# Base rows on ScalarE and GpSimd, three ranking groups and more warming products in a vision tower

### Which function is being tuned?

```python
# x: layer-normed h, (32, 37, 256);  s = 37, k = int(0.125 * s) = 4, kc = k - 1 = 3
weights = (x @ router_w)[..., 0] + router_b[0]
topv, topi = jax.lax.top_k(weights, k)
sel_mask = (weights > topv[:, -1][:, None])
sel_idx = jnp.sort(topi[:, :kc], axis=1)          # 3 tokens of each image
x_sel = x[bidx, sel_idx]
...                                               # rmsnorm, rope attention, wo, gelu feed-forward on x_sel
proc = x2 * w_sel[..., None]
out = jnp.zeros_like(x).at[bidx, sel_idx].set(proc)
return out + x * (1.0 - sel_mask)[..., None]      # h is this + h: h + x * flag are the "base rows"
```

### What does the change do?

The ranking groups are (0, 4), (4, 8) and (8, 11) instead of four, and the flags of all groups are computed in the sweep (before, those of the last group inside the routed block). A base row is made in two operations: ScalarE writes x * flag into one of five buffers (`base_part`), and GpSimd adds it to h (`base_row`); tiles 0 to 5 in the sweep, tiles 6 to 10 behind it, on GpSimd after the first power of the routed block's norm. Before, VectorE did two of the eleven ahead of the routed block's rope and three behind its attention, the others in the sweep or right after it. `pT_` of the first attention issues three warming products for tiles 0, 1, 2, 9 and 10 and waits for the probabilities after them, and the warming ahead of the last gathers grows from 4 to 10 products.

```diff
-ROUTED = ((0, 3), (3, 6), (6, 9), (9, T))
+ROUTED = ((0, 4), (4, 8), (8, T))
...
+        part9 = cut(arena_a, at, [R, 5, D])
...
# GpSimd
+            def base_row(t):
+
+                pool.wait_ge(s["part"], t + 1)
+                g.tensor_tensor(h[:, t, :], h[:, t, :], part9[:, t % 5, :], ALU.add).then_inc(s["base"], 1)
+
             sweep(...
-                  (lambda t: add_row(t, BP, "xn2", "hb2"), AT_QKV + 3))
+                  (lambda t: add_row(t, BP, "xn2", "hb2"), AT_QKV + 3), (base_row, AT_ROUTE + 8, 6))
...
                 g.tensor_tensor(t_sc[:, 3 + 4 * i:4 + 4 * i], t_sc[:, 2 + 4 * i:3 + 4 * i], mhalf[0:W3, :],
                                 ALU.pow).then_inc(s["sc"], 1)
+                if i == 0:
+                    for t in range(6, T):
+                        base_row(t)
...
# VectorE
-            def base_row(t):
-
-                k = next(k for k, (a, b) in enumerate(ROUTED) if a <= t < b)
-                dve.wait_ge(s["flag"], 3 * (k + 1))
-                v.scalar_tensor_tensor(h[:, t, :], xa[:, t, 0:D], flag9[:, t:t + 1], h[:, t, :], ALU.mult,
-                                       ALU.add).then_inc(s["base"], 1)
-
...
-                  (whole(token_weights), AT_ROUTE + 1), (whole(rank9), AT_ROUTE + 2), (whole(flags), AT_ROUTE + 4, ROUTED[-1][0]), (base_row, AT_ROUTE + 7, ROUTED[2][0]),
+                  (whole(token_weights), AT_ROUTE + 1), (whole(rank9), AT_ROUTE + 2), (whole(flags), AT_ROUTE + 4),
...
-            for t in range(ROUTED[2][0], T - 3):
-                base_row(t)
             dve.wait_ge(s["t_sin"], 2)
...
-            flags(len(ROUTED) - 1)
-            for t in range(T - 3, T):
-                base_row(t)
             dve.wait_ge(s["t_v"], 2)
...
# ScalarE
+            def base_part(t):
+
+                k = next(k for k, (a, b) in enumerate(ROUTED) if a <= t < b)
+                act.wait_ge(s["flag"], 3 * (k + 1))
+                if t >= 5:
+                    act.wait_ge(s["base"], t - 4)
+                a.activation(part9[:, t % 5, :], xa[:, t, 0:D], ACT.Copy, scale=flag9[:, t:t + 1]).then_inc(s["part"], 1)
+
             sweep(...
-                  (lambda t: outT(t, oT7, 1, 7, 2 * RP, "pv7", "op7", "oT7"), AT_ATT1 + 4), (qk7, AT_QKV + 3))
+                  (lambda t: outT(t, oT7, 1, 7, 2 * RP, "pv7", "op7", "oT7"), AT_ATT1 + 4), (qk7, AT_QKV + 3),
+                  (base_part, AT_ROUTE + 8, 6))
             a.activation(gam[:, 0:1], mhalf[:], ACT.Sin)
+            for t in range(6, T):
+                base_part(t)
             act.wait_ge(s["t_T"], 1)
...
# TensorE
-            def pT_(t, pr, w, bank, on, free, name, before):
+            def pT_(t, pr, w, bank, on, free, name, before, warm=()):
 
-                pe.wait_ge(s[on], t + 1)
                 if t == 0:
                     for done, n in before:
                         pe.wait_ge(s[done], n)
                 if t >= 1:
                     pe.wait_ge(s[free], t)
+                if t in warm:
+                    keep_warm(3, bank)
+                pe.wait_ge(s[on], t + 1)
...
-                  (lambda t: pT_(t, pr0, 2 * KK, 4, "pn0", "PT0", "pt0", (("xT2", T), ("hid", T))), AT_ATT0 + 4),
+                  (lambda t: pT_(t, pr0, 2 * KK, 4, "pn0", "PT0", "pt0", (("xT2", T), ("hid", T)), (0, 1, 2, 9, 10)), AT_ATT0 + 4),
...
-                  (pv7, AT_ATT1 + 4), (tq, AT_QKV + 3), (lambda n: keep_warm((4, 0, 6)[n]), AT_ROUTE + T, 3),
+                  (pv7, AT_ATT1 + 4), (tq, AT_QKV + 3), (lambda n: keep_warm((10, 0, 6)[n]), AT_ROUTE + T, 3),
```

More of the change, by code:

```diff
@@ L264, in vit_tower @@
             qm7 kb vm7 S7 smx7 ex7 sum7 pn7 pt7 PT7 pv7 oT7 op7 h7
-            rw tw G9 rank9 acc flag base aug t_row t_base t_scat
+            rw tw G9 rank9 acc flag part base aug t_row t_base t_scat
             tv sc t_ang t_sin t_hn t_T t_hnT t_next t_qkv t_v t_rot t_sub
```

### What does the profiler show before the change?

The page is one execution under the profiler, slowest core; times in us unless marked ns, Lnnn a source line. Parts: engine busy times, 40 slices in busy tenths (PEclk is TensorE's granted clock), DMA queues, the critical chain, the costliest instruction groups (busy, mean ns, idle before and its releaser), DMA issues.

```text
span 334.5 us, 7475 instructions
## 1 busy us (share of the span) xinstructions
PE 306.2 (92%) x2685; PEld 250.2 (75%) x2685; DVE 236.4 (71%) x640; ACT 156.2 (47%) x421; POOL 176.1 (53%) x285
## 2 busy tenths in 40 slices
PE   8999998999898997989999999999999979868985
PEld 8787888887676666879988565677777867747863
DVE  2999699488958687847775456756666798887930
ACT  3236766323442546835554454665666663430230
POOL 0598877455665356614453434786766657620021
PEclk9999999699999999999999999999999989998999
DMA  7999300100000300000000012011111111081010
GB/s 229 301 323 268 125 3 2 43 1 2 0 2 2 126 2 3 0 2 1 3 0 2 15 46 71 25 40 39 32 44 40 42 46 29 16 292 29 27 38 24
DMA packets 16985, 19.53 MB, mean 58 GB/s; under 512 B 4457, under 2 KB 14151, under 8 KB 16950
## 3 DMA queue, kind: packets, MB, share of 16 engines
q1 hardware_dynamic: 16854, 18.87, 19.3%
q0 software_dynamic: 96, 0.20, 0.2%
HBM read 16.48 MB, written 2.56 MB: 57 GB/s over the span
## 4 chain that ended last, share of the span: by engine, by line
PE 55%; DVE 21%; POOL 10%; issue 6%; ACT 3%; DMA 2%; SPq 1%; DVEq 0%; POOLq 0%; ACTq 0%
PE ps L1450 6%; PE ps L1421 5%; PE ps L1478 5%; PE ps L1378 4%; PE ps L1407 3%; PE ps L1350 3%; PE ps L1496 3%; PE ps L1453 3%; PE ps L1173 3%; POOL rs L489 3%; PE ps L1302 2%; DMA cst<-in_consts 2%; PE ps L1519 2%; PE ps L1231 2%; POOL arena_a L581 2%
## 5 line engine op out<-in xcount | busy, mean ns | idle before, releaser
L488 POOL TENSOR_SCALAR rs<-mv 111x1 f32<-111x1 f32 x66 | 17.9, 271 | 78.7 <-DVE mv L627 64.5
L489 POOL TENSOR_TENSOR rs<-rs,mhalf 111x1 f32<-111x1 f32 x66 | 39.9, 605 | 5.5
L1231 PE MATMUL ps<-folded,arena_a 128*111 128x256 f32 x132 | 30.3, 379 | 0.0
L803 DVE TENSOR_TENSOR arena_a<-ps,cst 111x512 f32<-111x512 f32 x11 | 7.6, 691 | 28.5 <-PE ps L1453 28.5
L558 POOL TENSOR_TENSOR h<-h,row 111x256 f32<-111x256 f32 x33 | 26.5, 805 | 0.0
L581 POOL TENSOR_TENSOR arena_a<-arena_a 111x512 f32<-111x512 f32 x11 | 13.9, 1267 | 23.6 <-DVE arena_a L806 23.6
L1231 PEld LDWEIGHTS ps<-folded,arena_a 128*111 128x111 f32 x132 | 22.3, 176 | 4.4
L1179 PE MATMUL ps<-ones 128*128 128x128 f32 x156 | 24.2, 319 | 1.0 <-POOL ones L506 1.0
L1407 PE MATMUL ps<-xhi,w1q 128*128 128x224 f32 (+1 forms) x96 | 22.8, 283 | 2.2 <-ACT hhi L1096 1.7
L774 DVE TENSOR_TENSOR h<-ps,h 111x256 f32<-111x256 f32 x33 | 13.8, 418 | 15.5 <-PE ps L1421 7.6
L1179 PEld LDWEIGHTS ps<-ones 128*128 128x128 f32 x156 | 23.4, 233 | 1.6 <-POOL ones L506 1.0
(11 more groups left out here) (239 smaller groups left out, 830.4 us busy)
## 6 DMA issues: line engine op xcount, KB each, us to landing
arena_a<-in_patches SPq DMA_DIRECT2D x10, 336.0 KB, 8.7
wide<-v_hbm SPq DMA_DIRECT2D x22, 96.0 KB
v_hbm<-v SPq DMA_DIRECT2D x11, 96.0 KB, 1.7
wide<-in_W1T SPq DMA_DIRECT2D x1, 1024.0 KB, 10.8
wide<-in_W2T SPq DMA_DIRECT2D x1, 1024.0 KB, 14.5
wide<-in_w1f SPq DMA_DIRECT2D x1, 1024.0 KB, 5.6
wide<-in_w2f SPq DMA_DIRECT2D x1, 1024.0 KB, 8.1
out<-h SPq DMA_DIRECT2D x10, 96.0 KB
```

The lines of the kernel that those rows point to most:

```text
L488: l(g.tensor_scalar(rs[:, t, 0:1], mv[:, t, 1:2], LN_EPS, None, ALU.add))
L489: l(g.tensor_tensor(rs[:, t, 1:2], rs[:, t, 0:1], mhalf[0:R, :], ALU.pow), shift)
L1231: last = m_.matmul(ps[0:R, 2 + t % 2, 0:D], pT[:, t % 2, c, 0:R], gW[:, c, :], start=(c == 0), stop=(c == PC - 1))
```

### What were the times without the change?

| | |
|---|---|
| median of 3 runs | 333.78 us (332.96 to 335.44) |
| the profiled execution's own time | 336.38 us |
| its span in the profile | 334.5 us |
| busy: TensorE, VectorE, ScalarE, GpSimd | 306.2, 236.4, 156.2, 176.1 us |
| mean granted TensorE clock | 0.98 |
| granted clock from 60 to 65 us, 270 to 275 us, 275 to 280 us, 300 to 305 us | 0.50, 0.82, 0.84, 0.66 |
| granted clock from 65 to 150 us (first attention within it) | 1.00 in each stretch of 5 us |
| share of the chain that ended last: TensorE, VectorE, GpSimd | 55%, 21%, 10% |

### Did it help?

New time over old: 1.0287, so slower.

The changed kernel takes 344.59 us (median of 10 runs, 342.04 to 346.15) where the kernel before takes 334.75 us: 1.0287 times as long, with a 95% interval of 1.0249 to 1.0325. The change makes the kernel slower by about 9.8 us. The span of the profiled execution grew from 334.5 to 342.9 us.

A forecast was written before the change was run, and what follows sets the result against it. In the last 45 us TensorE bounds until the last tile's projection, then a serial chain of ranking, gather and routed block; -1.2 - 0.9 - 0.9 + 1.2 = -1.8 us gives 332.0 us, between 329.8 and 334.4 us.

The forecast's parts named there:

- the regrouping and the way behind it: Last 45 us: second gather moved behind the last projection, -1.2 us; projection to end of last gather, -0.9 us.
- the base rows on ScalarE and GpSimd: Two base rows leave VectorE's chain in the routed block, -0.9 us; one GpSimd collision in the last ranking, +1.2 us.
- A collision with GpSimd costs VectorE 1.2 us, once, in the last ranking: Last ranking: GpSimd's eleven added rows slow one VectorE operation, as 1.51 us beside GpSimd against 0.28 us without; +1.2 us.
- strongest way to slower: Additions behind the first power collide with norm and angles too: four times 1.2 us against 3.0 us gain, 335.7 us.
- Two base rows leave VectorE's chain in the routed block: -0.9 us: Routed block: two base rows, 0.88 us, no longer stand on VectorE's chain; -0.9 us.
- TensorE sets the pace until the last tile's projection, so moving the second gather behind it gives -1.2 us: Ahead of the last projection: the 1.84 us second gather leaves, the first gather grows by 0.6 us; -1.2 us.
- The way from the last projection to the end of the last gather shrinks from 10.2 to 9.3 us: Behind the last projection: warming, four-tile gather, group sum, eight VectorE operations, three-tile gather; -0.9 us if warming holds the clock.
- The warming at the first attention gives nothing, either way: First attention: the added products fill waits at a clock that is full already; no gain or loss.

### Why was the prediction wrong?

The forecast was 332.0 us, 1.8 us faster than before, in a range of 329.8 to 334.4 us. The kernel takes 344.59 us against 334.75 us. The main cause of the slowdown is the placement of five GpSimd additions of base rows right behind the first power of the routed block's norm: with these five moved ahead of the power, and nothing else changed, the kernel took 339.48 us, so 5.1 of the 9.8 us came back. The second cause is the regrouping: three groups of four, four and three tiles, alone in the kernel before, took 339.26 us, 4.4 us more than its 334.84 us. By parts, the forecast gave the regrouping and the way behind it -2.1 us, and the base rows on ScalarE and GpSimd -0.9 + 1.2 = +0.3 us; measured alone the regrouping cost 4.4 us, and the moved base rows, without regrouping or warming, some 6.3 us (341.72 us, ratio 1.0189). Both parts failed.

Point by point:

- *A collision with GpSimd costs VectorE 1.2 us, once, in the last ranking.* The mechanism was right, size and place were wrong. The forecast took one GpSimd operation as the unit of waiting. In the profile the norm product waits for five of them in a row: 3.15 us instead of 0.48 us, beside 3.01 us of additions without a gap. The last ranking was hardly touched (its summing operation took 0.60 us instead of 0.28 us). This is the first step that failed: a term of 1.2 us, where 5.1 us came back when the additions moved. In the two profiles 2.7 us of that is the wait, and 2.3 us are TensorE's slower q, k, v products behind it, for which the sum had no term. The forecast had the collision with the norm only in its strongest way to slower, as four collisions of 1.2 us (335.7 us; its rounded terms add up to 335.6).
- *Two base rows leave VectorE's chain in the routed block: -0.9 us.* They left it, and nothing came of it: VectorE then waited for TensorE's q, k, v products, which took 5.10 us at the lower clock; from the start of the norm product to VectorE's first operation on them it was 6.3 us, before 3.2 us. With the additions moved the products took 2.83 us and that way 2.5 us, so that 0.7 of the 0.9 us came.
- *TensorE sets the pace until the last tile's projection, so moving the second gather behind it gives -1.2 us.* This is the second step that failed. With the three groups alone in the kernel before, the first ranking came one turn later on VectorE, ahead of tile 6's residual, and TensorE was idle for 3.52 us there, then ran below its full clock. The forecast looked at the gathers, which are TensorE's part of a group, and not at when the ranking of a larger first group can begin or what stands behind it on VectorE. With groups of three, four and four that wait was absent from the trace, the way from the first tile's residual behind the causal attention to the last tile's took 63.2 us instead of 69.2 us, and the ratio was 1.0061 instead of 1.0147 for four, four and three (the five additions ahead of the power in both); the intervals just touch.
- *The way from the last projection to the end of the last gather shrinks from 10.2 to 9.3 us.* It grew, to 13.5 us (295.68 to 309.22 us), and the path was another one. The sum had ten warming products and the gather of four tiles on it; they were done at 300.15 us, and TensorE then stood idle for 1.85 us. It waited for VectorE: the second ranking had held the last residual back to 297.29 us, and that tile's norm and token weights, for which the sum has no term, ended at 301.94 us. The last gather then took 3.65 us instead of 1.84 us, at a granted clock of 0.50 from 305 to 310 us: ten warming products did not hold the clock up in that execution. The clock is not all of it. With the three groups alone the granted clock was 1.00 along this way, and it still took 11.8 us.
- *The warming at the first attention gives nothing, either way.* Right, as far as the sum goes: all the added warming alone took 334.55 us against 334.84 us, ratio 0.9993.

Not every operation of VectorE waits beside GpSimd, and not every one waits for a whole run. The norm product reads two tensors from SBUF and waited 2.7 us, for all five additions; a residual that reads one of its operands from PSUM took its usual 0.42 us while GpSimd was busy from 281.65 to 282.83 us. The Trainium skill, page "GPSIMD Engine Reference", section "Key points", says that GpSimd shares its SBUF interfaces with VectorE and contends with instructions that have two SBUF inputs or run in a two-port mode. The trace agrees on these two operations, 3.15 us for the one and 0.42 us for the other. In the kernel with four groups and the additions ahead of the power, though, other operations waited only for the addition in progress among the same five: the sum of squares ahead of the norm, which reads SBUF alone, took 0.84 us instead of 0.42 us, and two small operations on one tensor in SBUF took 0.56 us each instead of 0.17 us: about 0.4 us of waiting each, less than one addition. Why the norm product waited for all five, and these did not, no run here shows.

After the wait TensorE's clock was low: it was busy for 2.04 us from 310 to 315 us and was granted 0.50, its lower level, from 315 to 320 us. From 305 to 310 us, behind a stretch with 2.33 us busy, it had been at 0.50 already. The Trainium skill, page "TensorE: Matmul & The Clock Gate", Part 1, calls the throttled state the default, which activity releases. The trace agrees with that here, the later fall coming behind 2.96 us of idling (311.46 to 314.43 us); how much of the time that followed is due to the wait was not separated from the changes of the clock between executions.

What stays open: the moved base rows alone and the three groups alone add up to some 3.2% (1.89 and 1.32), the change to 2.87%; the difference lies within the intervals. Of the groups' 4.4 us, the idle stretch, the low clock behind it and the longer way behind the last projection are shown in the trace, but not timed by themselves. And the added warming, on the chain at the first attention in the changed kernel's profile and in its own, cost nothing alone; where it was given back was not found. With four groups and the additions ahead of the power the kernel took 343.25 us (ratio 1.0209), as the flags of the last tiles came too late there and the additions held up the power; a kernel with four groups and the additions out of the way of both was not run.

### What carries over to other kernels?

Before work is moved to GpSimd "because it is idle", look at what VectorE does in the same microseconds: an operation of VectorE with two SBUF operands can wait for a whole unbroken run of GpSimd operations, as the norm product did here for five, even though others got in after one. Put such a run where VectorE waits for another engine: here, between the last flags and the last gather, and make sure that its inputs are ready by then, since what stands behind such a run in GpSimd's queue waits for it: with four groups the additions became ready late, and the power behind them started at 311.75 us, 1.8 us after the result it needs. When pieces are grouped into fewer and larger ones, ask first what the later start of the first piece collides with on the engine that serves the pipeline; the count of operations saved comes second.

### What did the runs show that was not expected?

- The five additions took 0.60 us each beside a waiting VectorE (3.01 us for five), where additions of the same shape had a mean of 0.81 us over the kernel before. Here VectorE pays, not GpSimd; where VectorE's operations got in between, in the kernel with four groups and the earlier additions, single additions took up to 0.85 us.
- With thirty more records of warming matmuls at the first attention and twelve more ahead of the last gathers, the time did not move (334.55 us, and 334.84 us before).
- The granted clock differs between executions at places where the kernels do the same: from 60 to 65 us it was 0.50 in the profile before and 1.00 in that of the changed kernel. A single profile's clock, and the microseconds that hang on it, is weak evidence; the medians carry the verdicts.
